# Exponentials batch by batch ahead of the copies, and spare bf16 matmuls on TensorE in a one-core alignment and attention kernel

## The chip, the cores and the metric

The kernel runs on one core of a Trainium2 chip. The metric is the device time of one execution in microseconds; the median of several executions counts. Five engines run side by side, each through its own list of instructions, and semaphores order them: PE (TensorE, matmuls; PEld is its weight load), DVE (VectorE), ACT (ScalarE), POOL (GpSimd) and SP (DMA issue).

## The reference, cut to what matters

Two layers on `x` of 16 batches, 56 tokens, 128 features, with a context of 1500 keys a batch. Layer 0 aligns tokens with keys by dynamic time warping and then runs a mixture of experts; layer 1 is cross-attention with 16 heads of 8 features, then again experts.

```python
    x = x + jnp.tanh(g_xattn[0]) * _L0_xattn_ref(ctx_1024, _layernorm(x, axis=-1))
    x = x + jnp.tanh(g_ffn[0]) * _L0_ffn_ref(_layernorm(x, axis=-1), ...)
    x = x + jnp.tanh(g_xattn[1]) * _L1_xattn_ref(_layernorm(x, axis=-1), ctx_1024, ctx_1024, mask, ...)
    x = x + jnp.tanh(g_ffn[1]) * _L1_ffn_ref(_layernorm(x, axis=-1), ...)
```

The alignment builds a cost table, walks it back from the end (one step for each of the 56 tokens but the first), and sums the context rows along the path. The attention masks scores with -1e9, so with this mask only the last keys of a batch matter unless a row is wholly masked; the kernel takes 125 keys and a branch takes in more if it has to.

```python
        scores = jnp.einsum('bhqd,bhkd->bhqk', q, k) / jnp.sqrt(jnp.float32(DK))
        scores = jnp.where(mask, jnp.float32(-1000000000.0), scores)
        attn = jax.nn.softmax(scores, axis=-1)
        ctx = jnp.einsum('bhqk,bhkd->bhqd', attn, v)
```

## The kernel before

Every engine's program is written out by hand in one order, with waits on named semaphores.

- **Backtrack** (L1343 to L1354, DVE alone): 55 steps of five small operations, each step raising `b_e`. Then DVE writes `Ed` (L1357), PE sends it to all partitions by two matmuls with ones (L597, `e_bc`), DVE copies it, and ACT (`edges`, L1035), DVE (`masks`, L1368) and PE (`path_sums`, L610) work through 24 chunks.
- **Layer 0's experts** (L653, L690 on PE, `gelu` L1057 on ACT, L1439 on DVE), 16 passes, the last of them mixed with the first batches of attention.
- **First batch loop**, batches 0 to 7, `h` from 0 to 11 on PE. Round h: `scores(h, 0)` (L715), `turn_p(h - 3, 0)` (four transposes, L722), `scores(h, 1)`, `products(h - 4)` (L730), `turn_p(h - 3, 1)`, `turn_out(h - 4)` (L738). DVE cuts the scores by the mask (L1472), takes the row maximum (L1482), and accumulates; POOL subtracts the maximum (L481, `a_sub`); ACT takes the exponential (L1079, `a_exp`), copies the turned halves out of PSUM (`copy_p`, L1083) and the outputs (`copy_out`, L1087). In round 9 PE also turns the half of x that the third layernorm leaves (L517), in round 10 it makes the second half's queries (L708).
- The exponentials go by pairs of batches: `exp_pair(p)` waits for `a_sub` of both and takes 2,000 elements a lane. ACT's tables hold one set of functions: an exponential, a square root (`root`, L942) and a gelu or silu each need an `ACT_TABLE_LOAD` when the set changes; a copy needs none.
- **The branch** (L867 on PE, with the same test on the other engines) is not entered with this input.
- **Second batch loop**, batches 8 to 15, the same rounds, with the first loop's output turned (`out_blocks`, L776) and projected (`project_out`, L785 and L786) in rounds 0 and 1, the fourth layernorm's transposes in round 3, the router's logits (L636) in round 4, and layer 1's experts (`hidden_2`, L671) from round 7. On DVE the routing (`softmax(2)`, `route_2(0)`) stands between the cuts of batches 14 and 15.
- The scores of a pair of batches share one of three buffers (`sS`).

Of the kernel before, what the change touches and what calls it, by code (L numbers as in the profile page):

```python
# [7 lines left out]
ACT = mybir.ActivationFunctionType  # L8
# [14 lines left out]
BR = -(-NK // NBLK)  # L23
# [74 lines left out]
def flamingo(nc, x, ctx, ctxT, mask, cst_h, small_h, bo_h, wg, pair_h, b2_h, w1, w2, w13, w2b, out):  # L98
# [3 lines left out]
    with st:  # L102
# [395 lines left out]
        def _(pe):  # L498
# [91 lines left out]
            pe.wait_ge(w_edge, SLOTS - 2)  # L590
            project(0)

            pe.wait_ge(e_tab, 1)
            pe.wait_ge(a_v, 4)
            W = NB * (NQ + 1) // 2
# [109 lines left out]
            def queries(H):  # L705

                pe.wait_ge(ht_sb, 5 + H)
                pe.matmul(PS[:, QB[H], :], S("wq"), HT[:, 4 * H:4 * H + 4, :], start=True, stop=True).then_inc(q_ps, 1)  # L708

            def score_blocks(b, part):  # L710

                for pr in range(2):
                    for g in (part, 2 + part):
                        k = 250 * (g % 2) + KC * pr
                        last = pe.matmul(PS[0:112, 4 + g // 2, k:k + KC], qbd[32 * g:32 * g + 32, b, 2 * pr:2 * pr + 2, :],  # L715
                                         kT[32 * g:32 * g + 32, b, :], start=True, stop=True, tile_position=(32 * g, 0))
                return last
# [33 lines left out]
            def turn_p(b, r):  # L751

                if b + r == 0:
                    pe.wait_ge(b2_add, 2)
                else:
                    pe.wait_ge(a_pT, 2 * b + r)
                pe.wait_ge(a_exp, b // 2 + 1)
                p_turned(b, r).then_inc(a_tp, 1)

            def products(b):  # L760
# [6 lines left out]
            def turn_out(b):  # L767

                pe.wait_ge(a_os, b + 1)
                out_turned(b).then_inc(a_bk, 1)  # L770

            def out_blocks(H):

                pe.wait_ge(a_fin, H + 1)
                for b in range(8):
                    last = pe.transpose(PS[0:64, 4 * H + b // 4, 112 * (b % 4):112 * (b % 4) + 112],  # L776
                                        oN[0:112, 8 * H + b].rearrange("p g d -> p (g d)"), C("ident")[0:112, 0:112])
                last.then_inc(a_tps, 1)
# [61 lines left out]
            for h in range(12):  # L840
                if h < 8:
                    scores(h, 0)
                if h < 3:
                    hidden_1(12 + h)
                if 3 <= h < 11:
                    turn_p(h - 3, 0)
                if h < 8:
                    scores(h, 1)
                if h == 3:
                    hidden_1(15)  # L850
                if h < 4:
                    outputs_of(11 + h)
                if h >= 4:
                    products(h - 4)
                if h == 4:
                    outputs_of(15)
                if h == 9:
                    transposes(3, 1)
                if h == 10:
                    queries(1)  # L860
                if 3 <= h < 11:
                    turn_p(h - 3, 1)
                if h >= 4:
                    turn_out(h - 4)

            pe.wait_ge(q_sb, 2)
            with pe.If(live > 1):  # L867
                tiny, one = C("zero")[0:1, 0:1], C("ones")[0:1, 0:1]
                pe.matmul(PS[0:1, 0, 0:1], tiny, one, start=True, stop=True).then_inc(g_s, 32)
                pe.matmul(PS[0:1, 0, 0:1], tiny, one, start=True, stop=True).then_inc(g_tp, 32)  # L870
                pe.matmul(PS[0:1, 0, 0:1], tiny, one, start=True, stop=True).then_inc(g_o, 16)
                pe.matmul(PS[0:1, 0, 0:1], tiny, one, start=True, stop=True).then_inc(g_bk, 16)
                with pe.Fori(1, live) as n:
                    project(n)
                    pe.wait_ge(a_v, 4 * n + 4)
                    for b in range(NB):
                        pe.wait_ge(g_acc, 16 * n + b)
                        score_blocks(b, 0).then_inc(g_s, 1)
                        pe.wait_ge(g_s, 32 * n + 2 * b + 1)
                        score_blocks(b, 1).then_inc(g_s, 1)  # L880
                        pe.wait_ge(g_exp, 16 * n + b + 1)
                        p_turned(b, 0).then_inc(g_tp, 1)
                        pe.wait_ge(g_pT, 32 * n + 2 * b + 1)
                        p_turned(b, 1).then_inc(g_tp, 1)
                        pe.wait_ge(g_pT, 32 * n + 2 * b + 2)
                        p_times_v(b).then_inc(g_o, 1)
                        pe.wait_ge(g_os, 16 * n + b + 1)
                        out_turned(b).then_inc(g_bk, 1)
                pe.wait_ge(g_acc, 16 * live)
                project(live)  # L890
                pe.wait_ge(a_v, 4 * live + 4)
                pe.matmul(PS[:, 0, 0:128], ident, ident, start=True, stop=True)

            for h in range(12):
                if h < 8:
                    scores(8 + h, 0)
                if h == 0:
                    out_blocks(0)
                if h == 1:
                    project_out(0)  # L900
# [19 lines left out]
                    turn_p(5 + h, 1)  # L920
                if h >= 4:
                    turn_out(4 + h)

            for j in range(18, 4 * NE):
                if j + 1 < 4 * NE:
# [13 lines left out]
        def _(act):  # L939
# [132 lines left out]
                act.wait_ge(b2_cf, H + 1)  # L1072
                act.activation(cfT[:, H, :], PS[0:32, BB[H], 0:128], ACT.Copy).then_inc(b2_t, 1)

            def exp_pair(p, w):

                act.wait_ge(a_sub, 2 * p + 2)
                S2 = sS[p % 3][0:112].rearrange("p b g k -> p (b g) k")[:, :, 0:w]
                act.activation(S2, S2, ACT.Exp).then_inc(a_exp, 1)  # L1079

            def copied_p(b, r):
# [69 lines left out]
            copy_ht(3, 0, 1.0)  # L1151
            for j in range(11, 14):
                gelu(j)
            exp_pair(0, KC)
            gelu(14)
            copy_p(0, 0)
            copy_p(0, 1)
            gelu(15)
            copy_p(1, 0)
            copy_out(0)  # L1160
            copy_p(1, 1)
            exp_pair(1, KC)
            copy_p(2, 0)
            copy_out(1)
            copy_p(2, 1)
            copy_p(3, 0)
            copy_out(2)
            copy_p(3, 1)
            exp_pair(2, KC)
            copy_p(4, 0)  # L1170
            copy_out(3)
            copy_p(4, 1)
            copy_p(5, 0)
            copy_out(4)
            copy_p(5, 1)
            root(3, 1)
            exp_pair(3, KC)
            copy_p(6, 0)
            copy_out(5)
            copy_ht(3, 1, 1.0)  # L1180
# [23 lines left out]
                projected(live)  # L1204

            copy_blocks(0)
            root(4, 0)
            exp_pair(4, KC + 1)
            copy_p(8, 0)
            copy_ht(4, 0, 1.0)  # L1210
            copy_p(8, 1)
            copy_p(9, 0)
            copy_out(8)
            copy_p(9, 1)
            exp_pair(5, KC + 1)
            copy_p(10, 0)
            copy_out(9)
            copy_p(10, 1)
            exponents(2)
            copy_p(11, 0)  # L1220
            copy_out(10)
            copy_p(11, 1)
            exp_pair(6, KC + 1)
            copy_p(12, 0)
            copy_out(11)
            silu(16)
            copy_p(12, 1)
            exp_pair(7, KC + 1)
            copy_p(13, 0)
            copy_out(12)  # L1230
            silu(17)
# [485 lines left out]
```

## Time and profile before

| | us |
|---|---|
| median of 3 runs | 580.55 (579.87 to 580.61) |
| the profiled execution | 578.05 |
| its span, first to last instruction | 576.2 |
| PE, DVE, ACT, POOL busy | 406.7, 354.3, 237.1, 81.4 |
| mean granted clock of PE | 0.759 |

### The profile page before, as it was taken

The numbers are of one execution on the slowest core, as the hardware profiler recorded it, in microseconds if no ns is written. First come the engines' busy times: TensorE is split into PE (matmuls) and PEld (weight loads), VectorE is DVE, ScalarE is ACT, GpSimd is POOL, SyncE is SP. The second block draws the span as 40 slices with busy tenths as digits, with TensorE's granted clock in tenths as the row PEclk, the third lists the DMA queues.
The fourth block names the chain that finished last, engine by engine and source line by source line (L and its number), as shares of the span: only waits on it lengthen the run. The fifth ranks groups of instructions, "written<-read, shape, count | busy, mean of one in ns | idle before, by whom it ended". The sixth has DMA issues, their size and how long they took to land.

```text
span 576.2 us, 7373 instructions
## 1 busy us (share of the span) xinstructions
PE 406.7 (71%) x2442; PEld 261.9 (45%) x2442; DVE 354.3 (61%) x1081; ACT 237.1 (41%) x421; POOL 81.4 (14%) x98
## 2 busy tenths in 40 slices
PE   1796874888840600019989989796677987898997
PEld 0342332444410400007856657674455755565765
DVE  4542475999942888877666557552346582567444
ACT  2285464877850300007554345536114355233121
POOL 9000022444410000000010003321013220000000
PEclk9999885555555855558999999955655578999899
DMA  9989887334655333000450000000000000000000
GB/s 275 376 263 253 200 202 147 132 131 150 162 132 132 137 131 132 38 0 2 164 218 1 2 0 1 1 1 1 3 1 1 1 0 2 1 1 0 17 2 16
DMA packets 36021, 49.43 MB, mean 86 GB/s; under 512 B 4267, under 2 KB 33436, under 8 KB 35596
## 3 DMA queue, kind: packets, MB, share of 16 engines
q1 hardware_dynamic: 35980, 48.93, 28.2%
q8 instruction: 21, 0.34, 0.3%
q14 instruction: 20, 0.16, 0.1%
HBM read 37.75 MB, written 5.88 MB: 76 GB/s over the span
## 4 chain that ended last, share of the span: by engine, by line
PE 42%; DVE 30%; ACT 8%; issue 8%; DMA 6%; SPq 4%; POOL 1%; POOLq 0%; DVEq 0%; ACTq 0%
PE PS L690 9%; PE PS L671 6%; DVE R L1325 5%; PE PS L722 4%; DVE mrow L1345 4%; PE PS L653 4%; PE PS L715 4%; SPq L425 4%; DVE mrow L1347 3%; PE PS L528 3%; PE PS L535 3%; DVE PS L1313 3%; DMA dist<-CA 3%; DVE e L1351 2%; DVE e L1353 2%
## 5 line engine op out<-in xcount | busy, mean ns | idle before, releaser
L671 PE MATMUL PS<-HT,VM 128*128 128x448 f32 x128 | 54.4, 567 | 3.2 <-ACT VM L1068 3.2
L544 PEld LDWEIGHTS PS<-R,cst 128*128 128x128 f32 x138 | 33.3, 300 | 49.6 <-DVE R L1325 38.7
L1439 DVE SCALAR_TENSOR_TENSOR X<-PS,sm,X 128x128 f32<-128x128 f32 x128 | 35.9, 343 | 28.7 <-PE PS L690 28.7
L467 POOL TENSOR_TENSOR diff<-R 128x188 f32<-128x188 f32 x70 | 34.8, 498 | 114.4 <-DVE PS L1318 113.0
L544 PE MATMUL PS<-R,cst 128*128 128x1 f32 x138 | 38.8, 351 | 15.6 <-DVE R L1325 8.3
L1325 DVE TENSOR_TENSOR_SCAN R<-PS,R 128x188 f32<-128x188 f32 x70 | 42.2, 603 | 5.9 <-ACT R L966 5.9
L597 PE MATMUL PS<-HS,cst 128*128 128x456 f32 x4 | 3.4, 1007 | 58.3 <-DVE HS L1357 58.3
L528 PE MATMUL PS<-CA,cst 128*64 128x376 f32 x128 | 29.1, 534 | 20.8 <-ACT CA L953 12.7
L1035 ACT ACTIVATE diff<-Eb,cst 128x448 f32<-128x448 f32 x24 | 15.2, 667 | 66.0 <-DVE Eb L1362 62.3
L1304 DVE TENSOR_SCALAR CA<-PS,st 128x376 f32<-128x376 f32 x32 | 19.4, 609 | 36.0 <-PE PS L535 24.4
L481 POOL TENSOR_TENSOR R<-R,mrun 112x1000 f32<-112x1000 f32 (+1 forms) x12 | 22.3, 1862 | 134.7 <-DVE mrun L1482 134.7
L715 PE MATMUL PS<-kT,R 32*112 32x125 f32 x256 | 32.1, 389 | 9.6 <-DVE CA L1472 3.8
L1068 ACT ACTIVATE VM<-PS 128x448 f32<-128x448 f32 x32 | 17.2, 543 | 46.4 <-PE PS L671 40.4
L690 PEld LDWEIGHTS PS<-VM,CA 128*128 128x128 f32 x256 | 32.5, 202 | 7.3 <-issue 4.2
L690 PE MATMUL PS<-VM,CA 128*128 128x128 f32 x256 | 33.1, 286 | 2.5 <-DVE X L1439 2.5
L671 PEld LDWEIGHTS PS<-HT,VM 128*128 128x128 f32 x128 | 24.0, 200 | 23.6 <-issue 18.7
L1083 ACT ACTIVATE R<-PS 125x448 f32<-125x448 f32 x32 | 17.4, 542 | 38.5 <-PE PS L722 38.5
L1472 DVE TENSOR_TENSOR R<-PS,VM 112x1000 f32<-112x1000 f32 x12 | 14.4, 1200 | 29.3 <-PE PS L715 29.3
L690 PE MATMUL PS<-CA 128*128 128x128 f32 x256 | 32.0, 278 | 0.0
L715 PEld LDWEIGHTS PS<-kT,R 32*112 32x112 f32 x256 | 23.4, 249 | 18.7 <-issue 9.4
L690 PEld LDWEIGHTS PS<-CA 128*128 128x128 f32 x256 | 30.1, 192 | 3.7 <-issue 2.9
L653 PE MATMUL PS<-HT,CA 128*128 128x448 f32 x64 | 27.6, 554 | 5.3 <-ACT CA L1057 5.3
(186 smaller groups left out, 830.5 us busy)
## 6 DMA issues: line engine op xcount, KB each, us to landing
VM<-in_ctxT SPq DMA_DIRECT2D x8, 752.0 KB, 10.3
CA<-in_ctx SPq DMA_DIRECT2D x1, 6000.0 KB
R<-in_ctx SPq DMA_DIRECT2D x1, 6000.0 KB
dist<-CA SPq DMA_DIRECT2D x32, 165.4 KB
R<-dist SPq DMA_DIRECT2D x7, 661.5 KB, 9.1
VM<-R SPq DMA_DIRECT2D x56, 82.2 KB, 2.2
CA<-in_ctxT SPq DMA_DIRECT2D x4, 752.0 KB, 11.4
VM<-in_ctxT SPq DMA_DIRECT2D x4, 744.0 KB, 7.8
```

Of the source, the lines that this page charges most:

```text
L425: sp.dma_start(Vcol[k::NBLK, j:j + n, :], Rv[k::NBLK, a:a + n, 1:SW]).then_inc(v_put, 16)
L467: pool.tensor_tensor(slot(diff[:, (t - 1) // 2 % 3], t - 1), Rv[:, t - 1, 1:SW], Rv[:, t - 1, 0:BR], ALU.subtract).then_inc(v_g, 1)
L528: pe.matmul(PS[64 * h:64 * h + 64, v % 3, 0:UW], C("ones")[:, 0:64], cSq[:, n % 2, 2 * uu + h, :], start=True, stop=False)
L544: pe.matmul(PS[:, 7, t:t + 1], C("shift"), Rv[:, t, BR:BR + 1], start=True, stop=True).then_inc(w_shift, 1)
L653: pe.matmul(PS[:, m % 2, 0:448], W1[:, e, 128 * a:128 * a + 128], tokens(H), start=True, stop=True).then_inc(h_ps, 1)
L671: pe.matmul(PS[:, HB[x], 0:448], W13[:, e, 256 * up + 128 * a:256 * up + 128 * a + 128], tokens(H), start=True, stop=True).then_inc(u_ps i ...
L690: last = pe.matmul(PS[:, OUTB[j], 128 * t:128 * t + 128], gT[:, j % 3, a, 128 * t:128 * t + 128], w[:, 2 * e + a, :], start=(a == 0), stop ...
L715: last = pe.matmul(PS[0:112, 4 + g // 2, k:k + KC], qbd[32 * g:32 * g + 32, b, 2 * pr:2 * pr + 2, :], kT[32 * g:32 * g + 32, b, :], start= ...
L722: last = pe.transpose(PS[0:KC, 6, 112 * i:112 * i + 112], scores_of(b)[:, 4 * r + i, 0:KC], C("ident")[0:112, 0:112])
L1325: dve.tensor_tensor_scan(Rv[:, t, 1:SW], slot(best, t), Rv[:, t, 1:SW], Rv[:, t, 0:1], ALU.min, ALU.add).then_inc(w_row, 1)
L1345: dve.scalar_tensor_tensor(mrow[:], C("rows"), E[:, NQ - n:NQ - n + 1], C("rows"), ALU.is_le, ALU.mult).then_inc(b_g, 1)
L1439: ins = dve.scalar_tensor_tensor(X[:, 4 * H + t, :], PS[:, OUTB[j], 128 * t:128 * t + 128], cf[:, 4 * H + t, e:e + 1], X[:, 4 * H + t, :], ...
```

## The change

On ACT the exponentials of batches 0 and 1 stay together; all others are taken one by one (1,000 or 1,008 elements a lane), each ahead of the copies of the batch before. On PE 26 spare bf16 matmuls of 376 columns follow the 51st backtrack step, and others stand in both loops and around the branch. What they write is read by nobody. `turn_p` waits for the exponential of its own batch.

```diff
+            pe.wait_ge(b_e, NQ - 5)
+            for _ in range(26):
+                pe.matmul(PS[:, 7, 0:2 * BR], weigh[:, 0, :], cb[:, 0, :], start=True, stop=True)
             pe.wait_ge(e_tab, 1)
...
+            def keep_busy(n, bank):
+
+                for _ in range(n):
+                    pe.matmul(PS[:, bank, 0:2 * BR], weigh[:, 0, :], cb[:, 0, :], start=True, stop=True)
...
-                pe.wait_ge(a_exp, b // 2 + 1)
+                pe.wait_ge(a_exp, b + 1)
                 p_turned(b, r).then_inc(a_tp, 1)
...
                 if h >= 4:
                     turn_out(h - 4)
-
+                if h >= 5:
+                    keep_busy(2, 2)
+
+            keep_busy(8, 2)
             pe.wait_ge(q_sb, 2)
+            keep_busy(6, 2)
             with pe.If(live > 1):
...
                 if h == 0:
+                    keep_busy(12, 3)
                     out_blocks(0)
...
                 if h >= 4:
                     turn_out(4 + h)
+                if h < 3:
+                    keep_busy(6, 3)
+                if 3 <= h < 7:
+                    keep_busy(2, 0)
...
-            def exp_pair(p, w):
+            def exp_first_pair():
 
-                act.wait_ge(a_sub, 2 * p + 2)
-                S2 = sS[p % 3][0:112].rearrange("p b g k -> p (b g) k")[:, :, 0:w]
+                act.wait_ge(a_sub, 2)
+                S2 = sS[0][0:112].rearrange("p b g k -> p (b g) k")[:, :, 0:KC]
+                act.activation(S2, S2, ACT.Exp).then_inc(a_exp, 2)
+
+            def exp_scores(b):
+
+                S2 = scores_of(b)[:, :, 0:KC + (b >= 8)]
+                act.wait_ge(a_sub, b + 1)
                 act.activation(S2, S2, ACT.Exp).then_inc(a_exp, 1)
...
-            copy_p(1, 0)
-            copy_out(0)
-            copy_p(1, 1)
-            exp_pair(1, KC)
...
+            for h in range(4, 8):
+                exp_scores(h - 2)
+                copy_p(h - 3, 0)
+                copy_out(h - 4)
+                copy_p(h - 3, 1)
+            exp_scores(6)
             copy_p(5, 0)
             copy_out(4)
             copy_p(5, 1)
+            exp_scores(7)
             root(3, 1)
-            exp_pair(3, KC)
             copy_p(6, 0)
```

In the second loop `exp_scores(8)` stands ahead of `root(4, 0)` and 9 behind it, 10 ahead of the copies of batch 9, and so on; 13 ahead of the copies of 12, 14 between those copies and `silu(16)`, 15 behind `silu(16)`, where the pair 14 and 15 stood.

ACT in the first loop, before, from the copies of batch 0 on (L1079 is `exp_pair`, L1083 a copy of a turned half, L1087 of an output):

```order
L1083 ACTIVATE R<-PS 125x448 [waits attn_p_transposed] x2
L1057 ACTIVATE CA<-PS,small 128x8x56 [waits expert_psum,hidden_psum] x2
L1083 ACTIVATE R<-PS 125x448 [waits attn_p_transposed]
L1087 ACTIVATE R<-PS 128x224 [waits attn_out_psum]
L1083 ACTIVATE R<-PS 125x448 [waits attn_p_transposed]
L1079 ACT_TABLE_LOAD
L1079 ACTIVATE R<-R 112x16x125 [waits attn_shifted]
```

And the same place after (L1106, L1110 are the copies, L1102 is `exp_scores`):

```order
L1106 ACTIVATE R<-PS 125x448 [waits attn_p_transposed] x2
L1074 ACTIVATE CA<-PS,small 128x8x56 [waits expert_psum,hidden_psum] x2
L1102 ACT_TABLE_LOAD
L1102 ACTIVATE R<-R 112x8x125 [waits attn_shifted]
L1106 ACTIVATE R<-PS 125x448 [waits attn_p_transposed]
L1110 ACTIVATE R<-PS 128x224 [waits attn_out_psum]
L1106 ACTIVATE R<-PS 125x448 [waits attn_p_transposed]
L1102 ACTIVATE R<-R 112x8x125 [waits attn_shifted]
```

The load and batch 2's exponential moved ahead of batch 1's two copies, and batch 3's stands ahead of batch 2's.

ACT at the square root of the third layernorm, before and after:

```order
L1083 ACTIVATE R<-PS 125x448 [waits attn_out_psum,attn_p_transposed]
L942 ACT_TABLE_LOAD
L942 ACTIVATE st<-st 128x4 [waits ln_var]
L1079 ACT_TABLE_LOAD
L1079 ACTIVATE R<-R 112x16x125 [waits attn_shifted]
```

```order
L1106 ACTIVATE R<-PS 125x448 [waits attn_out_psum,attn_p_transposed]
L1102 ACTIVATE R<-R 112x8x125 [waits attn_shifted]
L959 ACT_TABLE_LOAD
L959 ACTIVATE st<-st 128x4 [waits ln_var]
L1106 ACTIVATE R<-PS 125x448 [waits attn_out_psum,attn_p_transposed]
```

Batch 7's exponential now stands ahead of the root, and no exponential behind it.

PE at the end of the first loop, before, from the queries (L708) to the branch:

```order
L708 MATMUL PS<-HT,small 128x512
L722 MATMUL PS<-cst,R 125x112 x4
L738 MATMUL PS<-cst,R 112x128 x2
L730 MATMUL PS<-R,vC 17x112 x8
L738 MATMUL PS<-cst,R 112x128 x2
L867 COMPARE_AND_BRANCH
```

And after (L716 is `keep_busy`):

```order
L711 MATMUL PS<-HT,small 128x512
L730 MATMUL PS<-cst,R 125x112 x4
L746 MATMUL PS<-cst,R 112x128 x2
L716 MATMUL PS<-cb,weigh 128x376 x2
L738 MATMUL PS<-R,vC 17x112 x8
L746 MATMUL PS<-cst,R 112x128 x2
L716 MATMUL PS<-cb,weigh 128x376 x16
```

Two of the spare matmuls end round 10, and two of round 11 with fourteen more stand ahead of the branch.

## Rows read from the trace of the kernel before

**Rows 1.** The page, 40 slices: granted clock in tenths

```profile
PEclk9999885555555855558999999955655578999899
```

**Rows 2.** Stretches: busy time and records of each engine, clock, DMA

```profile
core 0: us, PE busy (x) PEld busy (x) DVE busy (x) ACT busy (x) POOL busy (x), PEclk, DMA share, GB/s
261.00:264.40 3.40, 2.73 (x22) 1.44 (x23) 2.46 (x4) 2.33 (x4) 0.00 (x0) 1.00 0.01 2
...
369.78:372.86 3.08, 0.01 (x2) 0.04 (x1) 0.24 (x1) 2.92 (x2) 0.73 (x1) 1.00 0.00 0
407.80:411.20 3.40, 1.03 (x19) 0.54 (x18) 1.91 (x4) 0.71 (x2) 0.00 (x0) 1.00 0.00 0
421.83:427.59 5.76, 5.76 (x17) 3.96 (x17) 0.00 (x0) 0.00 (x0) 1.09 (x1) 0.50 0.00 0
432.49:436.28 3.79, 0.00 (x1) 0.00 (x1) 3.41 (x15) 2.70 (x3) 0.79 (x1) 0.50 0.00 0
436.30:469.20 32.90, 30.98 (x202) 23.49 (x203) 20.78 (x53) 13.36 (x24) 9.34 (x5) 0.50 0.00 1
```

**Rows 3.** Timeline, PE: queries, then the first matmuls behind the branch

```profile
404.69 2.08 PE L708 MATMUL PS<-HT,small 128*128 128x512 f32 x2
...
414.49 1.18 PE L715 MATMUL PS<-kT,R 32*112 32x125 f32 x8 [3.14 <-issue]
415.60 1.70 PE L776 MATMUL PS<-cst,R 112*64 112x112 f32 x8
```

**Rows 4.** Timeline, 364 to 399 us: ACT, PE and DVE around two exponentials

```profile
364.57 1.15 ACT L1057 ACTIVATE CA<-PS,small 128x448 f32<-128x448 f32 x2
...
368.99 0.54 ACT L1083 ACTIVATE R<-PS 125x448 f32<-125x448 f32 x1 [2.02 <-PE PS L722]
...
369.55 1.28 ACT L1079 ACT_TABLE_LOAD   x1
...
370.84 1.87 ACT L1079 ACTIVATE R<-R 112x2000 f32<-112x2000 f32 x1
...
372.86 0.66 PE L722 MATMUL PS<-cst,R 112*125 112x112 f32 x4 [3.07 <-ACT R L1079]
...
395.10 1.12 DVE L1281 TENSOR_SCALAR HS<-X,mv,st 128x128 f32<-128x128 f32 x4
...
398.18 1.15 PE L722 MATMUL PS<-cst,R 112*125 112x112 f32 x4 [5.00 <-ACT R L1079]
```

**Rows 5.** Timeline, PE: steps of a round at clock 1.00, then at 0.50

```profile
364.03 0.68 PE L715 MATMUL PS<-kT,R 32*112 32x125 f32 x8
...
366.47 2.05 PE L690 MATMUL PS<-CA 128*128 128x128 f32 x16
...
368.36 0.59 PE L722 MATMUL PS<-cst,R 112*125 112x112 f32 x4
...
376.82 1.18 PE L715 MATMUL PS<-kT,R 32*112 32x125 f32 x8
...
382.57 1.18 PE L715 MATMUL PS<-kT,R 32*112 32x125 f32 x8
```

**Rows 6.** Timeline, PE: neighbouring bf16 matmuls, at 1.00 and at 0.50

```profile
80.64 0.32 PE L558 MATMUL PS<-cb,weigh 128*128 128x376 bf16 x1
80.80 0.32 PE L559 MATMUL PS<-zb,weigh 128*128 128x376 bf16 x1
...
164.79 0.52 PE L559 MATMUL PS<-zb,weigh 128*128 128x376 bf16 x1
165.10 0.52 PE L551 MATMUL PS<-zb,weigh 128*128 128x376 bf16 x1
```

**Rows 7.** Timeline: DVE's last operation of step 51, PE's broadcast

```profile
250.52 0.19 DVE L1353 CUSTOM_DVE_ANT_0 e<-e,cst 128x32 f32<-128x32 f32 x1
...
257.23 3.41 PE L597 MATMUL PS<-HS,cst 128*128 128x456 f32 x4 [58.33 <-DVE HS L1357]
```

**Rows 8.** Timeline, DVE: a row maximum, and batch 15's cut

```profile
375.75 1.20 DVE L1482 TENSOR_REDUCE mrun<-CA 112x8 f32<-112x1000 f32 x1
...
470.23 1.20 DVE L1472 TENSOR_TENSOR R<-PS,VM 112x1000 f32<-112x1000 f32 x1
```

More of the change, by code:

```diff
@@ L1153, in _ @@
                 gelu(j)
-            exp_pair(0, KC)
+            exp_first_pair()
             gelu(14)
@@ L1158, in _ @@
             gelu(15)
-            copy_p(1, 0)
-            copy_out(0)
-            copy_p(1, 1)
-            exp_pair(1, KC)
[L1163 to L1172, printed above, removed]
+            for h in range(4, 8):
[4 more added lines that the diff above has]
+            exp_scores(6)
             copy_p(5, 0)
@@ L1206, in _ @@
             copy_blocks(0)
+            exp_scores(8)
             root(4, 0)
-            exp_pair(4, KC + 1)
+            exp_scores(9)
             copy_p(8, 0)
@@ L1211, in _ @@
             copy_p(8, 1)
+            exp_scores(10)
             copy_p(9, 0)
@@ L1214, in _ @@
             copy_p(9, 1)
-            exp_pair(5, KC + 1)
+            exp_scores(11)
             copy_p(10, 0)
@@ L1218, in _ @@
             copy_p(10, 1)
+            exp_scores(12)
             exponents(2)
@@ L1222, in _ @@
             copy_p(11, 1)
-            exp_pair(6, KC + 1)
+            exp_scores(13)
             copy_p(12, 0)
             copy_out(11)
+            exp_scores(14)
             silu(16)
             copy_p(12, 1)
-            exp_pair(7, KC + 1)
+            exp_scores(15)
             copy_p(13, 0)
```

## The prediction

> **What bounds the kernel now.** I read the page's slices first [rows 1]: the line of granted clock shows 5 (the lower of TensorE's two levels, 1.2 GHz) for most of slices 27 to 32, some 374 to 461 us, where mostly 9 stands on both sides. Then the stretches of that part [rows 2]: from 436.3 to 469.2 us PE is busy 30.98 of 32.90 us at clock 0.50, so there it is bound by PE at half speed. The reader is to see also what PE did before each change of level. Before the fall at 373.6 us it had stood still for 3.08 us (369.78 to 372.86, still at clock 1.00). From 407.8 to 411.2 the clock stands at 1.00 again; ahead of that PE ran the query matmul, two records of 512 columns, 2.08 us [rows 3]; and in that stretch it worked 1.03 us, after which the clock is low again. The transposes and small score matmuls from 373.6 to 404 kept PE busy and the clock stayed at the low level. Last I read the timeline of ACT and PE around the waits. Two waits of PE are for an exponential: at 372.86 it had waited 3.07 us, at 398.18 5.00 us [rows 4]. In the first, ACT copied at 368.99, loaded a table (1.28 us) and took both batches at once (1.87 us), while PE needed one batch only.
>
> **The rounds, cold and warm.** A round h of the first batch loop is: scores, turn, scores, products, turn, output turn. Warm, the first four steps take 364.03 to 366.47 = 2.44 us; cold, a whole round takes 376.82 to 382.57 = 5.75 us [rows 5]. The fifth, a warm turn of four transposes, is 0.59 us [rows 5], overlapped 0.55; the output turn is two transposes, 0.3. A warm round is 2.44 + 0.55 + 0.3 = 3.3 us.
>
> **Cost of one spare matmul.** Neighbouring bf16 matmuls of 376 columns start 0.31 us apart cold (164.79, 165.10) and 0.16 us warm (80.64, 80.80) [rows 6]. Two in a round: 0.62 or 0.31.
>
> **Part 1, the last backtrack steps.** Step 51 of 55 ends about 250.7, the last about 256.0, and the broadcast of the ends starts at 257.23 [rows 7]. From 250.7 the 26 spare matmuls last 26 x 0.31 = 8.1 us if the clock stays low: to 258.8, 1.6 us too late. In the trace PE began the broadcast at 257.23 and the clock is at 1.00 from 261.0 [rows 2, 7]. If it rises as soon after the first spare matmul, at 254.2 to 254.5, 11 have run cold by then and 15 follow at 0.16 to 256.6 or 256.9, in time. The broadcast, 3.41 us cold [rows 7], then takes half, 1.7. What follows it is an ACT and DVE chain whose start moves with it. Gain 1.6; bounds -1.6 (never warm) and +1.7.
>
> **Part 2, exponentials batch by batch, first loop.** The exponential of 2,000 elements a lane takes 1.87 us, a copy of 448 takes 0.54 [rows 4]: (1.87 - 0.54) / 1552 = 0.86 ns each, so one of 1,000 is about 1.0 us (estimate), and a pair split in two costs ACT 0.15 us more. ACT waits more than it works in these rounds; that hides it. Now, step by step. Batch 2's exponential stands before the copies of batch 1. ACT is done with its gelu at 365.7 [rows 4], loads to 367.0, takes the exponential to 368.05 and only then copies batch 1's first half, to 368.6; PE turns the second half then, at 368.65 instead of 368.36. The copy of it ends at 369.9, and PE turns batch 2 at 370.15 instead of 372.86: the 3 us wait is gone, and so is the idle time that stood before the fall of the clock. I therefore take the rounds after it as warm: 3.3 + 0.31 of spare = 3.6 us each. In them DVE has two passes of 1.20 us [rows 8] and a small copy, ACT 1.0 + 0.54 + 0.54 and a shorter copy, some 2.4, both under 3.6. Three rounds with scores and one without (2.8) bring batch 6's first turn to 370.15 + 10.2 + 2.8 = 383.2; it stood at 398.18. So far 15.0 us.
>
> What is late next is the square root of the layernorm. ACT takes batch 7's exponential first, which by the same steps waits for GpSimd until about 383.15, then loads (1.28), takes the root by 385.65, and DVE, which stands in that layernorm, needs a reciprocal and the 1.12 us of scaling [rows 4], to 387.0. Queued behind the layernorm on DVE is the accumulation that PE's products wait for: PE idles from 383.8 to 387.35. Idle time of that length stood before the fall at 373.6, so I take the clock as low after it. Cold products, four transposes, two turns, products and 0.6 of spare are 0.9 + 1.0 + 1.1 + 0.5 + 0.6 + 1.1 + 0.9 = 6.1 us: the query matmul starts at about 393.5 instead of 404.69 [rows 3]. **Gain 11.1.** Were that idle harmless, it would start at 390.9, gain 13.8, and run 1 us shorter: 15. Below, if the weak work of the rounds lets the clock drop at once, three rounds cost 5.75 + 0.6 = 6.35, the fourth 4.3, two more half-rounds 8.5: the query matmul at 401.5, gain 3.2.
>
> The Trainium skill (ScalarE: Activation LUTs, What ACT_TABLE_LOAD costs) says that a switch costs 1.28 us of load and 1.38 of drain, and that functions should be batched by set. The row has 1.28 and the exponential starting 1.29 us after the load [rows 4]; the order shows seven loads in this part before and seven now. By the page's price batch 2's exponential and the root would each be 1.4 us later and the gain of this part 8.3; by the row it is the 11.1 above.
>
> **Part 3, around the branch.** After its last output turn PE stands 3.14 us ("issue") until the scores at 414.49 [rows 3]. Fourteen spare matmuls (sixteen with the last round's two) lie there: 2.2 us warm, 4.4 cold. The branch needs the sequencer and not the array, so most of it runs beside them: 0.4 us on the path warm, 1.3 cold. The twelve after the first scores are 1.9 us (3.7), while the transposes behind them only waited 1.1 us for DVE: another 1.8 us with the 0.5 already lost. Against that PE should now be warm: eight transposes 1.70 -> 0.85 [rows 3], the output projection 5.76 -> 2.9 [rows 2], three half scores 1.6 shorter. Sum 0.85 + 2.85 + 1.6 - 0.4 - 1.8 = **3.1**. The three sixes lie in PE's waits for DVE (one is 3.79 us [rows 2]).
>
> **Part 4, second loop.** That 3.79 us of idle time waits for a layernorm on DVE that no spare matmul covers past its first microsecond, so I take the clock as low after it. Whether two spare matmuls a round (0.62 us) raise it again no row shows; the full cold rounds around them did not, and that is the case it is nearest to. The rounds then gain from the split (no wait for the second of a pair, 1 us in each of three) and lose 4 x 0.62: against the 3.1 above, 1.8 is left when DVE's routing chain ends (470.23 [rows 8]). Batch 15 alone instead of 14 and 15 is 0.9 shorter just behind it. Sum of parts 3 and 4: **2.7**. If the clock stayed high, DVE would set the pace (two passes of 1.20 us and about 1 us of small operations a round): the 33.9 us from 436.3 to 470.2 would be some 27, and the 1.3 lost above is not lost either: 8.4 us more.
>
> **Sum.** 1.6 + 11.1 + 2.7 = 15.4; 0.4 off for the time the clock takes to rise near the branch: 15.0. The profiled execution took 578.05 us, so 563.0; the median of the runs, 580.55, lies 2.5 above it, and I forecast **565.5**.
>
> **Rivals.**
> (B) The clock stays high through the second loop too, because the sixes and the twos suffice. For it: some work goes on in all but two waits. Against: PE still idles about 4 us. 565.5 - 8.4 = 557, and 553 if it also survives the layernorm of the first loop.
> (C) Removing the one idle wait isn't enough; the rounds' transposes and scores let the clock fall at about 373 anyway. For it: from 373.6 to 404 such rounds never raised it. Against: from 364 to 369 they ran at the high level with little else. Part 2 then gives 3.2 instead of 11.1, the second loop the same: 573.5.
> (D) Slower: the spare matmuls don't raise the clock at all and are so much more PE work. Then 26 of them put the broadcast 1.6 late, those at the branch cost 1.3 + 3.7 - 1.1 and two sixes 1.2, the rounds of the second loop 1.3 more than they gain, and part 2 gives 3.2 back: with nothing warm in the branch stretch about +6 = 586. It decides if 8 us of uninterrupted spare matmuls at 251 don't raise the clock. Against: 2 us of the query matmul did.
>
> **Chances and range.** A 0.50, B 0.22, C 0.20, D 0.05, and 0.03 that gain and cost cancel within 0.2%, about what a measurement of this kernel can tell from no change. Faster 0.92, same 0.03, slower 0.05. The range 553 to 576 takes in B and C with the 2 us that their own bounds add on the slow side; A alone is 561 to 569.
>
> **What would show it.** Right: PE's broadcast in under 2 us; no wait of PE for an exponential over 1 us; the query matmul some 11 us earlier; clock 1.00 from 370 to about 387, low to the branch, high after it, and low again from the second layernorm. Wrong: clock 0.50 at 375 (C), 1.00 at 440 (B), or the twelve spare matmuls at 0.31 us each with DVE's normalisation long done (D).

## The result, and the profile after

| | before | after |
|---|---|---|
| median, us (4 runs each) | 580.49 (579.87 to 580.61) | 564.81 (562.55 to 565.94) |
| ratio, 95% interval | | 0.9727 [0.9693, 0.9762] |
| profiled execution, its span, us | 578.05, 576.2 | 565.73, 563.8 |
| mean granted clock | 0.759 | 0.796 |
| PE, DVE, ACT, POOL busy, us | 406.7, 354.3, 237.1, 81.4 | 411.0, 354.9, 237.9, 81.5 |

The change gains 15.7 us by the medians. PE is busy for 4 us more and the kernel is shorter: a wait of 3 us is gone, and the share of time at the low clock fell. The page's line of the granted clock, the answer to [rows 1]:

```profile
PEclk9999696555555585557999999997965588999999
```

The low level now fills slices 31 and 32 and part of 30, 33 and 34, instead of 27 to 32. I read both traces at the same instructions, as distances, since the profiled execution of after was already 3.3 us late at the last operation of backtrack step 51 (it starts at 253.84 against 250.52), in code that the change does not touch:

| us | before | after | gained | forecast |
|---|---|---|---|---|
| last operation of step 51 to broadcast | 6.71 | 6.70 | 0.0 | 0 |
| broadcast to the second half's query matmul | 147.46 | 134.85 | 12.6 | 1.6 + 11.1 |
| query matmul to batch 10's cut on DVE | 30.3 | 30.1 | 0.2 | 3.1 |
| batch 10's cut to batch 15's | 35.2 | 36.1 | -0.9 | -1.3 |
| batch 15's cut to the end | 106.0 | 102.2 | 3.8 | 0.9 |

The sum is 15.7, against the 15.0 of the forecast; with the 3.3 us of scatter ahead of it the spans differ by 12.4.

The timeline of PE at the end of the backtrack (start, duration, engine, line, count, idle time ahead and what ended it) answers to [rows 7]:

```profile
254.09 6.56 PE L595 MATMUL PS<-cb,weigh 128*128 128x376 bf16 x26 [51.20 <-DVE sm L1372]
260.54 1.80 PE L600 MATMUL PS<-HS,cst 128*128 128x456 f32 x4
```

The spare matmuls took 6.56 us and ended just in time, since the broadcast follows step 51 at the same distance; it took 1.80 us instead of 3.41.

In the first batch loop the 3 us wait of [rows 4] is gone. PE's timeline shows batch 2 turned at 372.76 with no idle time ahead of it, and one score block to the next 3.58 us apart:

```profile
372.15 0.68 PE L723 MATMUL PS<-kT,R 32*112 32x125 f32 x8
372.76 0.69 PE L730 MATMUL PS<-cst,R 112*125 112x112 f32 x4
...
375.31 0.48 PE L716 MATMUL PS<-cb,weigh 128*128 128x376 bf16 x2
375.73 0.68 PE L723 MATMUL PS<-kT,R 32*112 32x125 f32 x8
...
379.31 0.68 PE L723 MATMUL PS<-kT,R 32*112 32x125 f32 x8
```

At the third layernorm PE waits as forecast: ACT's root comes behind batch 7's exponential, DVE scales, and PE's products wait behind both:

```profile
385.72 1.03 ACT L1102 ACTIVATE R<-R 112x1000 f32<-112x1000 f32 x1
...
386.77 1.28 ACT L959 ACT_TABLE_LOAD   x1
388.06 0.20 ACT L959 ACTIVATE st<-st 128x4 f32<-128x4 f32 x1
...
388.52 1.11 DVE L1300 TENSOR_SCALAR HS<-X,mv,st 128x128 f32<-128x128 f32 x4
389.55 0.29 DVE L1531 COPY R<-PS 112x136 f32<-112x136 f32 x1
...
389.99 0.95 PE L738 MATMUL PS<-R,vC 125*17 125x112 f32 x16 [3.42 <-DVE R L1531]
...
395.39 1.12 PE L711 MATMUL PS<-HT,small 128*128 128x512 f32 x2
```

Around the branch, PE. The sixteen spare matmuls cover most of what was 3.14 us of "issue" [rows 3]; then the twelve, and a wait that ends at the output projection:

```profile
400.65 0.43 PE L746 MATMUL PS<-cst,R 128*112 128x128 f32 x2 [0.47 <-ACT R L1110]
400.92 2.71 PE L716 MATMUL PS<-cb,weigh 128*128 128x376 bf16 x16
404.80 0.68 PE L723 MATMUL PS<-kT,R 32*112 32x125 f32 x8 [1.17 <-issue]
405.42 2.08 PE L716 MATMUL PS<-cb,weigh 128*128 128x376 bf16 x12
407.34 0.93 PE L784 MATMUL PS<-cst,R 112*64 112x112 f32 x8
...
412.30 0.76 PE L793 MATMUL PS<-bo,cst 1*128 1x128 f32 x2 [1.44 <-DVE VM L1553]
```

The stretches between the changes of clock answer to [rows 2]:

```profile
core 0: us, PE busy (x) PEld busy (x) DVE busy (x) ACT busy (x) POOL busy (x), PEclk, DMA share, GB/s
371.30:386.60 15.30, 14.82 (x170) 10.94 (x170) 10.92 (x24) 10.88 (x19) 7.43 (x4) 1.00 0.01 2
386.57:389.99 3.42, 0.01 (x1) 0.04 (x2) 1.50 (x6) 2.10 (x4) 0.00 (x0) 0.77 0.00 0
388.40:395.20 6.80, 5.21 (x48) 4.26 (x48) 1.70 (x7) 2.30 (x5) 0.00 (x0) 0.50 0.00 0
395.20:412.30 17.10, 11.66 (x102) 7.18 (x95) 8.85 (x14) 3.22 (x6) 0.78 (x1) 1.00 0.02 4
410.86:412.30 1.44, 0.01 (x1) 0.03 (x1) 1.26 (x2) 0.00 (x0) 0.78 (x1) 1.00 0.00 0
412.30:418.05 5.75, 5.75 (x16) 3.96 (x16) 0.00 (x0) 2.33 (x2) 1.10 (x1) 0.50 0.01 3
412.30:453.30 41.00, 39.75 (x222) 28.11 (x222) 21.47 (x45) 14.46 (x25) 10.64 (x7) 0.50 0.00 1
453.30:463.50 10.20, 7.28 (x55) 4.42 (x54) 9.10 (x35) 6.64 (x10) 1.68 (x1) 1.00 0.01 2
```

The first row is where the clock used to be low, and the seventh what is left to get: 41 us in which PE is busy 39.75 us at half speed. The clock fell at 412.3, where the projection starts, so the projection took 5.75 us as before [rows 2] and not 2.9.

### The profile page after: what moved, and what is told of

The parts are those of the page before. It is cut to its first block, busy times and chain, and to the rows that moved or that the text cites. A ratio compares the mean times of both kernels' runs of the same rounds, so it can differ in the third digit from the quotient of the medians.

```text
span 563.8 us, 7565 instructions
## 1 busy us (share of the span) xinstructions
PE 411.0 (73%) x2534; PEld 260.2 (46%) x2534; DVE 354.9 (63%) x1081; ACT 237.9 (42%) x428; POOL 81.5 (14%) x98
## 4 chain that ended last, share of the span: by engine, by line
PE 42%; DVE 33%; DMA 7%; ACT 7%; issue 6%; SPq 5%; POOL 1%; DVEq 0%; ACTq 0%; POOLq 0%
PE PS L693 8%; PE PS L674 7%; SPq L425 4%; DVE R L1344 4%; DMA dist<-CA 4%; DVE mrow L1364 4%; PE PS L656 4%; PE PS L723 3%; DVE mrow L1366 3%; PE PS L730 3%; DVE PS L1332 3%; PE PS L528 3%; PE PS L535 2%; DVE e L1370 2%; DVE e L1372 2%
## 5 line engine op out<-in xcount | busy, mean ns | idle before, releaser
L595 PE MATMUL PS<-cb,weigh 128*128 128x376 bf16 x26 | 6.6, 433 | 51.2 <-DVE sm L1372 51.2
L693 PEld LDWEIGHTS PS<-VM,CA 128*128 128x128 f32 x256 | 30.5, 192 | 6.9 <-issue 3.7
L693 PE MATMUL PS<-VM,CA 128*128 128x128 f32 x256 | 31.2, 276 | 2.5 <-DVE X L1458 2.5
L693 PEld LDWEIGHTS PS<-CA 128*128 128x128 f32 x256 | 30.1, 192 | 3.7 <-issue 2.9
L723 PE MATMUL PS<-kT,R 32*112 32x125 f32 x256 | 27.3, 341 | 2.7 <-DVE CA L1491 1.2
L1106 ACT ACTIVATE R<-PS 125x448 f32<-125x448 f32 x32 | 17.4, 542 | 26.6 <-PE PS L730 26.6
L595 PEld LDWEIGHTS PS<-cb,weigh 128*128 128x128 bf16 x26 | 3.2, 128 | 54.3 <-DVE sm L1372 51.4
```

The lines of the kernel that those rows point to most:

```text
L693: last = pe.matmul(PS[:, OUTB[j], 128 * t:128 * t + 128], gT[:, j % 3, a, 128 * t:128 * t + 128], w[:, 2 * e + a, :], start=(a == 0), stop ...
```

## The experiments

Three questions stood open: which of the two halves of the change gives the gain; what the spare matmuls inside the rounds do; and why the second loop stayed cold. A fourth came from ACT's timeline of after, which had a late step that the prediction did not name. The kernels e1 to e4 ran together, then e5 to e8, then e9 to e11; a ratio is to the kernel before in the same group. The intervals quoted are from 4 runs, or 6 for e3 and e4 and 10 for e2.

**e1, the exponentials alone.** The changed kernel without any spare matmul.

```diff
-            pe.wait_ge(b_e, NQ - 5)
-            for _ in range(26):
-                pe.matmul(PS[:, 7, 0:2 * BR], weigh[:, 0, :], cb[:, 0, :], start=True, stop=True)
...
-                if h >= 5:
-                    keep_busy(2, 2)
-            keep_busy(8, 2)
-            keep_busy(6, 2)
...
-                    keep_busy(12, 3)
...
-                if h < 3:
-                    keep_busy(6, 3)
-                if 3 <= h < 7:
-                    keep_busy(2, 0)
```

> The changed kernel without any spare matmul; the exponentials stay batch by batch. Theory: what moved the time is the exponential ahead of the copies, which takes away PE's 3.1 us of idle time ahead of the fall of the clock; the rounds of the first loop then hold the high level by their own work. So clock 1.00 from 372 to about 387 without spares, the query matmul within 1 us of where the changed kernel has it, the broadcast cold again (3.4 us, 1.6 lost), and near the branch 0 to 2 us won because nothing spare stands there: 564 to 567. Rival: the two spares a round hold the clock; then it falls in the first loop and the time is 573 to 576.

Measured: 569.19 us (565.36 to 571.11), ratio 0.9837 [0.9799, 0.9876]: slower than the 564 to 567 expected, and faster than the rival's 573 to 576. The stretch of its first batch loop:

```profile
372.00:388.60 16.60, 13.31 (x162) 10.01 (x161) 11.12 (x26) 12.74 (x21) 7.29 (x4) 1.00 0.01 2
```

The clock stood at 1.00 from 337.4 to 388.6 us with no spare matmul in the kernel. So the fall at 373.6 went with the wait; neither the transposes and scores of the rounds nor the lack of spare matmuls brings it here. The exponentials alone give 11.0 us by the medians of this group and 9.5 by the ratio, where both halves together (e4) give 15.8 and 15.0.

**e2, the spare matmuls alone.** The kernel before, with every spare matmul of the change and the exponentials still in pairs.

```diff
+            pe.wait_ge(b_e, NQ - 5)
+            for _ in range(26):
+                pe.matmul(PS[:, 7, 0:2 * BR], weigh[:, 0, :], cb[:, 0, :], start=True, stop=True)
...
+                if h >= 5:
+                    keep_busy(2, 2)
```

> The kernel before with all spare matmuls of the change, exponentials in pairs. Theory: the idle time of 3.1 us before the pair's exponential stays, the clock falls behind it, and the spares are extra work in cold rounds: broadcast 1.6 us shorter, 7 x 0.62 us of spares partly in waits, about 3 us lost around the branch: 580 to 584. Rival: the spares hold or raise the clock by themselves: 565 to 572.

Measured: 577.51 us (575.24 to 579.19), ratio 0.9963 [0.994, 0.9987]. It was forecast at 580 to 584, the kernel before or slower, and came out a little faster. In the traces the broadcast gave its 1.6, the second loop lost 1.3, the stretch between query matmul and batch 10's cut won 1.1, and the end won 1.6, with one low stretch fewer there (see part 4 below). In the trace the old wait stands and the clock falls with it at 372.8, spare matmuls or not:

```profile
373.05 1.15 PE L730 MATMUL PS<-cst,R 112*125 112x112 f32 x4 [3.07 <-ACT R L1096]
```

```profile
366.00:372.80 6.80, 3.98 (x52) 3.29 (x48) 3.80 (x7) 4.31 (x5) 1.86 (x1) 1.00 0.00 0
372.80:393.30 20.50, 19.93 (x145) 14.73 (x146) 9.63 (x18) 6.83 (x13) 5.57 (x3) 0.50 0.01 2
```

The broadcast to the query matmul took 145.89 us, 1.6 less than before, which is the broadcast alone. Behind that the clock came up in pieces (393.3 to 396.7, 403.5 to 410.4, 413.8 to 424.0), where before it had come up from 407.8 to 411.2 only. The halves give 11.0 and 2.7 us by the medians of the group, 9.5 and 2.1 by the ratios; both together (e4) give 15.8 and 15.0. So 2 to 3 us come only when both are in, or are noise: each ratio's interval is 1.4 to 2.3 us wide on either side.

**e3, the first pair's semaphore raised by one.** In after, ACT's timeline has a table load that waits for POOL, and the exponential directly behind it:

```profile
357.70 1.28 ACT L1096 ACT_TABLE_LOAD   x1 [4.50 <-POOL R L481]
358.99 1.87 ACT L1096 ACTIVATE R<-R 112x2000 f32<-112x2000 f32 x1
360.88 1.28 ACT L1074 ACT_TABLE_LOAD   x1
```

The only new thing about that exponential is that it raises `a_exp` by 2. The order of instructions shows that the wait went to the load. ACT ahead of batch 0 and 1's exponential, before and after:

```order
L1079 ACT_TABLE_LOAD
L1079 ACTIVATE R<-R 112x16x125 [waits attn_shifted]
```

```order
L1096 ACT_TABLE_LOAD [waits attn_shifted]
L1096 ACTIVATE R<-R 112x16x125
```

So the load, which used to be over while POOL was still at work, now starts when POOL is done. e3 raises by one and shifts the waits.

```diff
-                pe.wait_ge(a_exp, b + 1)
+                pe.wait_ge(a_exp, max(b, 1))
...
-                act.activation(S2, S2, ACT.Exp).then_inc(a_exp, 2)
+                act.activation(S2, S2, ACT.Exp).then_inc(a_exp, 1)
```

> The changed kernel, with the first pair's exponential raising its semaphore by 1 instead of 2 and the waits on it one lower to match. In the changed kernel ACT's table load for the first pair waits for GpSimd (357.70, by the trace 6.2 us later than before in its own time, where the rest is 1.7 later), because the wait stands on the load; here the load has no wait. Theory: the 1.06 us that ACT, PE and DVE lose between 346 and 367 us come back: 563.8 or 0.2% less than the changed kernel, the load within 0.2 us of the gelu before it. Rival: the load's lateness is covered (PE has its own work there), and the time is the changed kernel's within 0.1%.

Measured: 564.39 us (561.42 to 565.96), ratio 0.9739 [0.9703, 0.9775]. ACT in its trace:

```profile
351.38 1.28 ACT L1096 ACT_TABLE_LOAD   x1
355.82 1.87 ACT L1096 ACTIVATE R<-R 112x2000 f32<-112x2000 f32 x1 [3.15 <-POOL R L481]
```

The load is early again, and the broadcast to the query matmul is 133.88 us instead of 134.85 (133.87 in e6, which has the same edit). That 1 us is seen in the traces; the medians can't tell it, as the next run shows.

**e4, the changed kernel once more**, for the 3.3 us that its first profile lost ahead of step 51 and as a yardstick for the group.

```diff
 (no difference from the changed kernel)
```

> The changed kernel again on the same chip as the three others, for comparison. Everything up to the 51st backtrack step is unchanged code; in the profile of the changed kernel it ended 3.4 us later than in that of the kernel before. Theory: that is scatter between executions of the transfers and the distance stage, so the step falls elsewhere between 250.5 and 254 us here, and the time is 562 to 566. Rival: it is the change's own cost (code placed elsewhere), and the step is at 254 again, in every kernel with this PE program.

Measured: 564.39 us (562.2 to 567.42), ratio 0.9741 [0.9705, 0.9777]. The last operation of step 51 started at 251.01: the 3.3 us were scatter between executions. So is a stretch at the low clock from 333.4 to 340.2 in this trace, in the experts' part, which made its broadcast to query 137.23 us.

**e5, no spare matmuls in the rounds** (e3 without the twos of both loops).

```diff
-                if h >= 5:
-                    keep_busy(2, 2)
...
-                if 3 <= h < 7:
-                    keep_busy(2, 0)
```

> As e3 (the changed kernel with increments of one), without the two spare matmuls that end each round: none in rounds 5 to 11 of the first loop (the 14 ahead of the branch stay) and none in rounds 3 to 6 of the second; the twelve and the sixes stay. Theory: the rounds of the first loop hold the high level by themselves, as they did without any spares, and in the second loop the twos are 4 x 0.62 us on PE's path: from the cut of batch 10 to that of batch 15 34.2 us as without spares, not 35.1 to 36.1; broadcast to query matmul 134 to 135 us; time 562.5 to 564.5. Rival: the twos are what raises the clock early in the second loop (it is at 1.00 from 444.6 or 453 with them, from 460 without), and without them the stretch from batch 15's cut to the end, 102 to 103.5 us with them, is 2 or more longer; time 565 to 567.

Measured: 559.57 us (557.54 to 562.87), ratio 0.9647 [0.9602, 0.9693], below the 562.5 to 564.5 expected. Faster than e3 by about 5 us, and the clock in the first loop stands at 1.00 all the same, from 267.3 to 386.7. Of the 6.1 us by which its trace is shorter than e3's behind the broadcast, 1.7 lie behind batch 15's cut, where e3 happened to have a low stretch and e5 had none; that part is no cost of the twos. In the second loop it is low for as long as in after:

```profile
410.60:451.60 41.00, 39.76 (x243) 28.43 (x243) 26.76 (x66) 16.47 (x29) 11.21 (x6) 0.50 0.00 1
```

In that length, without the twos, 243 records fit where after had 222. The twos are not what holds the clock in the first loop, and no earlier rise is seen from them here (low for 41.0 us in after and e4, 34.1 in e3); at the low clock they are plain cost.

**e6, the waits of the second loop filled** (e3 with nine spare matmuls ahead of the projection, and 22 instead of 6 behind batch 10's scores).

```diff
                 if h == 1:
+                    keep_busy(9, 3)
                     project_out(0)
...
-                    keep_busy(6, 3)
+                    keep_busy((6, 6, 22)[h], 3)
```

> As e3, with spare matmuls in the two idle stretches of PE at the start of the second loop: nine ahead of the output projection (PE waits 1.44 us for DVE there, after which the clock falls) and 22 instead of 6 behind the scores of batch 10, ahead of the wait for the fourth layernorm. Theory of the prediction's rival B: the clock then stays high, the projection takes 2.9 instead of 5.8 us, and the rounds go at DVE's pace: the cut of batch 15 comes some 8 to 10 us earlier than in e3, 553 to 557. Rival: transposes and score matmuls let the clock fall in the rounds whatever stands ahead; then the projection's 2.9 us are won and the rest is as in e3: 561 to 562; and slower than e3 (566) if the clock is low when the 22 start, since they then take 6.8 us.

Measured: 553.07 us (548.8 to 555.46), ratio 0.9505 [0.9447, 0.9563]. The stretches: ahead of the first fall, the projection, the short low stretch, the rounds, and a second low stretch:

```profile
407.60:412.80 5.20, 5.20 (x32) 3.49 (x33) 1.88 (x3) 1.96 (x2) 1.87 (x1) 1.00 0.00 0
409.72:413.18 3.46, 3.46 (x17) 2.39 (x17) 0.00 (x0) 2.33 (x2) 1.07 (x1) 0.95 0.00 0
412.85:416.26 3.41, 3.41 (x16) 1.70 (x15) 1.82 (x3) 0.32 (x1) 0.00 (x0) 0.50 0.00 0
418.00:436.70 18.70, 17.02 (x183) 12.36 (x181) 14.94 (x35) 10.65 (x20) 8.35 (x5) 1.00 0.00 1
436.74:446.98 10.24, 10.24 (x50) 6.45 (x51) 9.24 (x33) 5.49 (x10) 1.87 (x1) 0.50 0.01 2
```

And PE at the filled places:

```profile
408.19 1.61 PE L716 MATMUL PS<-cb,weigh 128*128 128x376 bf16 x9
...
417.65 3.68 PE L716 MATMUL PS<-cb,weigh 128*128 128x376 bf16 x22
421.87 0.68 PE L723 MATMUL PS<-kT,R 32*112 32x125 f32 x8 [0.55 <-DVE CA L1492]
```

The projection took 3.46 us instead of 5.75, the wait behind batch 10's scores is 0.55 us instead of e3's 1.18, and batch 10's cut to batch 15's took 27.4 us against 35.1 in e3. This is near rival B, at its price (it put some 27), brought about by 25 more spare matmuls at two places. But the fill did not keep the clock up: it fell at 412.85, at the end of the projection, with PE busy without a break since 407.60. What changed is how long it stayed low, 3.4 us instead of 34.1 in e3; it was up again ahead of the 22. The second low stretch, from 436.74, cost nothing: e10, at the high clock there, took the same 27.38 us. Which of the two places brings how much, no run separates.

**e7, the root's wait of the first loop filled** (e3 with 20 spare matmuls in round 9 ahead of the products).

```diff
+                if h == 9:
+                    keep_busy(20, 2)
```

> As e3, with 20 spare matmuls (3.2 us at the high level) in round 9 of the first loop, ahead of the products that wait for the third layernorm, where PE idles 3.42 us and the clock falls. Theory: it then stays at 1.00 to the query matmul, and products, transposes and turns between cost 3 us instead of 5.5: broadcast to query matmul 131 to 132 us instead of 133.9; time 1.5 to 2.5 below e3. Rival: the fall there has another cause than the idle time, or costs nothing since ACT and DVE set the pace of that stretch: 133.5 or more and e3's time.

Measured: 560.52 us (559.86 to 561.25), ratio 0.9646 [0.9616, 0.9675]: 3.9 below e3, where 1.5 to 2.5 was expected. PE:

```profile
383.52 3.35 PE L716 MATMUL PS<-cb,weigh 128*128 128x376 bf16 x20
387.10 0.58 PE L738 MATMUL PS<-R,vC 125*17 125x112 f32 x16 [0.23 <-DVE R L1533]
```

The clock stood at 1.00 from 267.3 to 407.2, and the broadcast to the query matmul took 131.75 us instead of 133.88. This 2.1 us is the fill's; another 1.2 lie behind batch 15's cut, where e3 had one low stretch more in the experts.

**e8, both fills; e9 and e10, both fills with fewer spare matmuls in the rounds; e11, four instead of twelve ahead of the outputs' transposes.** e8 is e3 with the lines of e6 and e7; e9 drops from it the twos of both loops, as e5 did; e10 those of the first loop only:

```diff
-                if h >= 5:
-                    keep_busy(2, 2)
```

and e11 is e10 with this:

```diff
-                    keep_busy(12, 3)
+                    keep_busy(4, 3)
                     out_blocks(0)
```

> As e3, with the spare matmuls of both: 20 in round 9 of the first loop, nine ahead of the output projection and 22 behind the scores of batch 10. Theory: the two gains add, 551 to 555. Rival: the first fill changes where the clock stands at the branch and so nothing of the second's gain holds: no better than the better of the two.

> As e8 (both fills), without the two spare matmuls that end each round in either loop. Theory: what holds the clock is that no wait of PE is left uncovered; the rounds hold it by themselves, and the twos are 0.3 us each on PE's path: in the second loop the cuts of batches 11 to 14 stay at 3.3 to 5.6 us apart, and the time is 1 to 3 below e8: 549 to 552. Rival: in the second loop PE waits in the rounds too (for the logits, for ACT), and without the twos the clock falls there: 554 to 558.

> As e8, without the twos of the first loop only; those of the second loop's rounds 3 to 6 stay. Theory as above for the first loop: rounds 5 to 7, 3.58 us each with the twos, take 3.3 us; 0.8 to 1.5 us less than e8 in all (550.5 to 552). If e9 is above this by 2 or more, the twos of the second loop pay for themselves.

> As e10, with four spare matmuls instead of twelve ahead of the output transposes behind the branch, where PE waits 1.1 us for DVE at most. Theory: at the high level the twelve take 1.9 us, so the transposes, and with them the projection, come 0.7 to 1.2 us earlier: 549.5 to 551. Rival: they are what keeps the clock high behind the branch's idle time; with four it is low at the projection, which then takes 5.8 us instead of 3.3: 553 to 555.

| | median, us | ratio, 95% interval | query to cut 10 | cut 10 to cut 15 | cut 15 to end |
|---|---|---|---|---|---|
| e8 | 552.41 | 0.9495 [0.9459, 0.9531] | 27.5 | 30.1 | 103.4 |
| e9 | 551.36 | 0.9491 [0.9433, 0.9549] | 29.3 | 29.3 | 103.5 |
| e10 | 551.02 | 0.9494 [0.9438, 0.9551] | 29.2 | 27.4 | 102.1 |
| e11 | 551.21 | 0.9499 [0.9443, 0.9555] | 27.2 | 28.9 | 103.5 |

The gains of e6 and e7 do not fully add: from e3, e6 gives 11.3 us and e7 3.9, and both together 12.0. In e8's trace the 22 ran cold, and batch 11's scores came behind them with no wait, so there the fill itself was the path (the clock had fallen at 413.75, behind the projection, though nine spare matmuls had filled the wait ahead of it):

```profile
419.22 6.00 PE L716 MATMUL PS<-cb,weigh 128*128 128x376 bf16 x22
```

The four kernels can't be told apart by their intervals, so e11's 551.21, just above the 549.5 to 551 expected, says nothing for or against the twelve. In all four the projection ran at the high clock or nearly so (3.3 us, 3.7 in e9), and in three the clock fell in its last part or just behind it, with PE busy for 4.9 us or more up to the fall: at 413.75 in e8 (low for 10.2 us), 411.50 in e9 (10.2) and 409.86 in e11 (6.8). Only in e10's trace is the second loop at the high clock from the outputs' transposes to batch 15:

```profile
403.80:448.10 44.30, 37.17 (x333) 25.27 (x331) 33.24 (x83) 21.49 (x35) 13.10 (x7) 1.00 0.01 1
```

These versions, 551 us, beat both the kernel before (580.5) and the changed one (564.8).

## Why the prediction was right in size, and which steps missed

- **Part 1, right.** Forecast 1.6, measured 1.6. The clock rose 4.6 us after the first spare matmul (254.09 to 258.7), not 3.5 to 3.8, and the last of the 26 ended as the broadcast was due; there was no slack.
- **Part 2, right in its sum.** Forecast 11.1 for the start of the query matmul, measured 11.0. Rounds took 3.58 us (forecast 3.6), an exponential of 1,000 elements 1.03 (estimate 1.0), PE's wait for the layernorm 3.42 (forecast 3.55), and the clock fell after it. Two things were missed and nearly cancelled, by luck. The first pair's table load, with the wait put on it, made its exponential 1 us later (e3). And the cold steps from the products to the query matmul, added up to 6.1, took 5.40 (389.99 to 395.39): the durations in the rows overlap, and their starts lie closer. The clock rose at 395.2, just ahead of the query matmul, which took 1.12 us and not 2.08; that 1 us falls into the next stretch and was in no term. The Trainium skill (ScalarE: Activation LUTs, What ACT_TABLE_LOAD costs) puts 1.38 us of drain beside the 1.28 of load; here the exponential starts 1.29 us after the load (357.70 and 358.99), so the row held, and the 8.3 that the Trainium skill's price would give was not the result.
- **Part 3, the step that failed.** "Against that PE should now be warm: ... the output projection 5.76 -> 2.9 [rows 2], three half scores 1.6 shorter": forecast 3.1, measured 0.2, the unforecast 1 us of the query matmul included. The transposes did run warm (0.93 us against 1.70), the branch cost what was put (output turn to scores 4.15 us, 3.59 before). But the clock fell at 412.3, after a wait of 1.44 us for DVE ahead of the projection, so the projection and the half scores ran cold. I had looked for falls only at the 3 us waits, and placed the next at the fourth layernorm. e6 shows the price of the error: with both waits filled, this stretch and the next are 10.0 us shorter than in e3 (55.5 against 65.5). What brings the clock down there is open. The 1.44 us wait stands ahead of the fall in after, e2, e3, e4, e5 and e7 (in e5 the fall came 2.3 us into the projection, with PE at work); but in e6, e8, e9 and e11 the wait was filled and the clock fell all the same, 2.8 to 4.0 us behind the start of the projection. What the fill bought is a projection at the high clock and a low stretch of 3.4 to 10.2 us instead of 34 to 41.
- **Part 4, loop near by luck, tail wrong.** Forecast -1.3 to batch 15's cut, measured -0.9; e5 confirms that the twos are cost. The terms as I wrote them (1 us in each of three rounds, less 4 x 0.62) add up to +0.5 and not to -1.3, so that number was near by luck: the split gives 1.0 in all here (34.2 us in e1 against 35.2), and the spare matmuls take 1.9 back (36.1 in after). The tail was put at 0.9 and gained 3.8. The kernel before had two stretches of 3.40 us at 0.50 in it (479.5 and 534.1), with PE busy throughout, worth up to 1.7 us each. After had one of 6.8 us (463.5 to 470.3), right behind the cut, where PE waits anyway, and none past it. The other traces bear this out. With the exponentials split, the end takes 101.8 us with no low stretch (e5), 102.1 to 102.3 with the one at the cut (after, e4, e7, e10), and 103.4 to 103.5 with one in the experts (e1, e3, e6, e8, e9, e11). So some 3 of the 3.8 us are low stretches that the one trace had and the other had not, and the rest is near the 0.9 put for the split. These stretches come and go, but not out of nothing: PE has just waited there. In before ahead of both, and in after at the second of the two places, with no fall behind it:

```profile
479.28 1.73 PE L671 MATMUL PS<-HT,VM 128*128 128x448 f32 x2 [2.82 <-ACT VM L1068]
533.13 2.96 PE L690 MATMUL PS<-VM,CA 128*128 128x128 f32 x16 [2.46 <-DVE X L1439]
```

```profile
522.41 2.05 PE L693 MATMUL PS<-VM,CA 128*128 128x128 f32 x16 [2.47 <-DVE X L1458]
```

The 2.46 us wait stands in all 13 traces, and in six the clock fell 1.0 to 1.4 us behind its end (before, e1, e2, e3, e8, e9); a wait of 2.12 us near 331 us stands in all 13 too, with a fall behind it in two (e1 at 334.0, e4 at 333.4). Why the same wait is followed by a fall in one execution and not in the next is open.
- **The rivals.** C fell with the first row of after's stretches, and e1 settles it without spare matmuls. D fell with the broadcast (its own terms add up to about 5 us lost, not 6). B did not happen; e10 makes it happen, and e6 nearly.
- **The sum** came within 0.7 us since part 3's shortfall of 2.9 us and the tail's surplus of 2.9 cancelled. That was luck, and the total alone would have hidden both.

## What to carry to other kernels

Look for the wait ahead of a fall of the clock and take the wait away: splitting one operation so that its consumer needs only its own half gave 9.5 to 11 us, while spare work alone gave 2 to 3. Where a wait can't go, put spare matmuls in it, as long as the wait itself at the high clock. Read the clock again after: a filled wait kept it up at the root (e7), while behind the filled wait at the projection it fell in four traces of five, for a shorter time than before. Inside rounds that were busy already, spare matmuls cost 4 us or so where the second loop was cold (e5 against e3), and between e8, e9 and e10 no cost of them is seen. After an edit that changes what an operation signals, look again at which instruction carries its wait.

## What the runs showed of the hardware that I had not expected

- In the first loop, rounds of transposes and scores went on at the level that they met. At 1.00 it stayed from 372.0 to 388.6 us (e1, PE busy 13.31 of 16.60), and at 0.50, with PE busy 19.93 of 20.50 us, it did not rise until 393.3 (e2).
- A wait of 1.44 us stood ahead of the fall at 412.3. The ones that I had priced, ahead of the falls at 373.6 before and 388.4 after, were 3.08 and 3.42 us. Waits of 2.1 and 2.5 us were followed by a fall in some executions and not in others. And the clock fell with no wait of PE near: at 412.85 in e6, where PE was busy for all of the 5.20 us before.
- The one activation here that raises its semaphore by 2 has its wait on the table load ahead of it, not on itself (357.70 in after, against 351.38 and 355.82 in e3): 1 us.
- Two executions of one program differ by more than its steps would suggest: the last operation of step 51 starts at 250.52 in before, 253.84 in after and 251.01 in e4, and a low stretch in the experts' part comes and goes. Distances between the same instructions in two traces are to be read, not times from the start.
